# c as the tail of the tap row, turned to a column by a TensorE product

## What was changed

c stands behind the taps of k in one input row of 640 numbers, which one load brings to partition 0. A TensorE product of its last 128 numbers with a single one writes c as a column of PSUM bank 0; ScalarE and VectorE read it there. The load of c is gone. One warming product fewer runs ahead, and the product of c stands ahead of the product of the taps.

```diff
-WARM = (12, 2, 12)
-
-TAP_BANKS = (3, 5, 4)
+WARM = (11, 2, 12)
+
+TAP_BANK = 5
...
-        c_vector, tap_row = sb("c_vector", 1), prod
-        repeated_taps = lambda k: bank[TAP_BANKS[k]].rearrange("p (t d) -> p t d", t=TAPS)
+        c_vector, rows = bank[0][:, 4:5], prod
+        repeated_taps = bank[TAP_BANK].rearrange("p (t d) -> p t d", t=TAPS)
...
-                def repeat_taps(k):
-                    n = TAPS * D
-                    pe.wait_ge(s("tap_row_loaded"), 16)
-                    pe.matmul(bank[TAP_BANKS[k]], constants[0:1, 0:P], tap_row[0:1, n * k:n * k + n], start=True, stop=True).then_inc(s("taps_repeated"), 1)
-
-                repeat_taps(1)
+                pe.wait_ge(s("rows_loaded"), 16)
+                pe.matmul(c_vector, rows[0:1, TAPS * D:TAPS * D + D], constants[0:1, 0:1], start=True, stop=True).then_inc(s("c_turned"), 1)
+                pe.matmul(bank[TAP_BANK], constants[0:1, 0:P], rows[0:1, 0:TAPS * D], start=True, stop=True).then_inc(s("taps_repeated"), 1)
...
-                act.dma_start(tap_row[0:1, TAPS * D:2 * TAPS * D], a["taps"][:, TAPS * D:2 * TAPS * D]).then_inc(s("tap_row_loaded"), 16)
-                act.dma_start(c_vector[:], a["c"]).then_inc(s("c_loaded"), 16)
+                act.dma_start(rows[0:1, 0:TAPS * D + D], a["rows"]).then_inc(s("rows_loaded"), 16)
...
-                act.wait_ge(s("c_loaded"), 16)
-                act.activation(silu[:, 1:2], c_vector[:], ACT.Exp, scale=-1.0).then_inc(s("c_exp"), 1)
+                act.wait_ge(s("c_turned"), 1)
+                act.activation(silu[:, 1:2], c_vector, ACT.Exp, scale=-1.0).then_inc(s("c_exp"), 1)
...
-                        dve.tensor_tensor(silu[:, 0:1], silu[:, 3:4], c_vector[:], ALU.mult).then_inc(s("silu_ready"), 1)
+                        dve.tensor_tensor(silu[:, 0:1], silu[:, 3:4], c_vector, ALU.mult).then_inc(s("silu_ready"), 1)
```

More of the change, by code:

```diff
@@ L1151, in _ @@
                 dve.wait_ge(s("taps_repeated"), 1)
-                dve.tensor_tensor(wtap4[:, 1], bc(wqkv[:, 1], 1, TAPS), repeated_taps(1), ALU.mult).then_inc(s("wtap1_ready"), 1)
+                dve.tensor_tensor(wtap4[:, 1], bc(wqkv[:, 1], 1, TAPS), repeated_taps, ALU.mult).then_inc(s("wtap1_ready"), 1)
                 dve.wait_ge(s("v_inputs_loaded"), 32)
@@ L1550, in arrange @@
         xb = np.ascontiguousarray(f["attn_hidden_states"][b].reshape(NT, P, D).transpose(1, 0, 2))
-        cores.append(dict(shared, first=first, x=xb, c=np.ascontiguousarray(f["c"][b][:, None])))
+        cores.append(dict(shared, first=first, x=xb, rows=np.concatenate([taps[:, TAPS * D:2 * TAPS * D], f["c"][b][None]], axis=1)))
     return cores
```

## The program it belongs to

```python
mod = (_silu(L0_c) @ L0_wmod).reshape(L0_c.shape[0], 6, 1, -1)
sa, ca, ga, sb, cb, gb = (mod[:, 0], mod[:, 1], ...)
h = _layernorm(x, axis=-1) * (1 + ca) + sa
...
q = _short_conv(hidden_states @ Wq.T, qconv_w)
k = _short_conv(hidden_states @ Wk.T, kconv_w)
v = _short_conv(hidden_states @ Wv.T, vconv_w)
```

## Baseline

| | us |
|---|---|
| time, median of 2 runs | 136.54 (136.29 to 136.79) |
| the profiled execution's own time | 134.93 |
| span of its slowest core (core 4) | 133.1 |
| TensorE busy in that span | 97.5 |
| VectorE busy | 89.0 |
| ScalarE busy | 56.6 |
| GpSimd busy | 43.6 |

### Its profile

How to read it: one execution, slowest core, us unless ns; L and a number is a source line. 1 busy time by engine, 2 the same in 40 slices (tenths; PEclk the granted TensorE clock), 3 DMA queues, 4 the chain that set the end, 5 groups by cost and what they waited for, 6 DMA issues and landing times.

```text
span 133.1 us, 4104 instructions; the slowest of 8 cores (131.0 to 133.1 us)
## 1 busy us (share of the span) xinstructions
PE 97.5 (73%) x1693; PEld 71.9 (54%) x1694; DVE 89.0 (67%) x308; ACT 56.6 (43%) x135; POOL 43.6 (33%) x78
## 2 busy tenths in 40 slices
PE   6979999992444677394495799654268789699993
PEld 6948754571443556272373486444146659535672
DVE  0550699999999663218948848785759795961641
ACT  3170401791001343261482386377341424289940
POOL 5031430007998988999910000000000820000000
PEclk9995999999555555555555555555555776999998
DMA  3789999629100000000000011170330000000011
GB/s 115 124 145 230 260 218 252 167 40 202 39 5 0 5 5 7 0 7 0 5 0 5 2 39 42 42 158 17 75 76 0 2 0 5 0 0 0 5 39 39
DMA packets 12132, 7.90 MB, mean 59 GB/s; under 512 B 8593, under 2 KB 11505, under 8 KB 11890
## 3 DMA queue, kind: packets, MB, share of 16 engines
q1 hardware_dynamic: 11824, 7.52, 24.9%
q10 hardware_dynamic: 290, 0.13, 0.3%
HBM read 6.34 MB, written 1.34 MB: 58 GB/s over the span
## 4 chain that ended last, share of the span: by engine, by line
PE 42%; DVE 29%; DMA 11%; issue 9%; ACT 5%; SPq 1%; ACTq 1%; DVEq 0%
DMA shared<-v_padded 4%; DMA c_vector<-in_c 4%; PE psum L686 4%; PE psum L514 4%; DVE mx_tile L1370 4%; PE psum L613 3%; PE psum L557 3%; PE psum L588 3%; PE psum L623 3%; DMA v_padded<-paths 3%; PE psum L710 2%; PE psum L760 2%; PE psum L791 2%; DVE prod L1298 2%; PE psum L784 2%
## 5 line engine op out<-in xcount | busy, mean ns | idle before, releaser
L1117 POOL TENSOR_TENSOR base<-h,fourth 128x512 f32<-128x512 f32 x1 | 1.3, 1267 | 36.5 <-DVE h L1337 36.5
L477 PE MATMUL psum<-constants 128*128 128x128 f32 x62 | 10.2, 332 | 1.1 <-POOL constants L1036 1.1
L1370 DVE TENSOR_REDUCE mx_tile<-psum 128x2 f32<-128x512 f32 (+4 forms) x16 | 9.9, 648 | 1.1 <-PE psum L710 1.1
L477 PEld LDWEIGHTS psum<-constants 128*128 128x128 f32 x62 | 9.6, 244 | 1.6 <-POOL constants L1036 1.1
L557 PE MATMUL psum<-shared 96*32 96x16 f32 x256 | 4.1, 215 | 8.0 <-DMA shared<-v_padded 4.3
L710 PE MATMUL psum<-early 96*128 96x128 bf16 (+3 forms) x41 | 6.8, 292 | 3.5 <-DVE mx_tile L1370 2.2
L1018 ACT ACTIVATE shared<-psum 128x512 f32<-128x512 f32 (+1 forms) x16 | 8.2, 570 | 1.3 <-remote 0.8
L363 ACT ACT_TABLE_LOAD x6 | 7.7, 1283 | 2.2 <-issue 2.1
L597 PE MATMUL psum<-uC,kC 32*32 32x32 f32 x120 | 5.2, 245 | 4.5 <-DVE uC L1238 3.4
L557 PEld LDWEIGHTS psum<-shared 96*32 96x32 f32 x256 | 3.8, 155 | 8.3 <-issue 8.3
L1238 DVE TENSOR_TENSOR uC<-WU,psum 128x32 f32<-128x32 f32 x15 | 2.7, 177 | 7.1 <-PE psum L588 7.1
(11 more groups left out here) (251 smaller groups left out, 282.5 us busy)
## 6 DMA issues: line engine op xcount, KB each, us to landing
shared<-in_toep SPq DMA_DIRECT2D x1, 1536.0 KB, 14.1
fourth<-in_fourth SPq DMA_DIRECT2D x1, 1098.0 KB, 15.7
shared<-v_padded SPq DMA_DIRECT2D x1, 768.0 KB, 5.4
third<-in_third SPq DMA_DIRECT2D x1, 711.5 KB, 12.6
early<-qk_slots SPq DMA_DIRECT2D x3, 192.0 KB, 3.4
early<-in_taps SPq DMA_DIRECT2D x2, 256.0 KB, 8.2
qk_slots<-parts SPq DMA_DIRECT2D x4, 96.0 KB, 1.9
v_padded<-paths SPq DMA_DIRECT2D x4, 64.0 KB, 2.9
```

The lines of the kernel that those rows point to most:

```text
L477: pe.matmul(bank[to][:, 3 * P:], constants[:, 0:P], constants[:, 0:P], start=True, stop=True)
L1370: dve.tensor_reduce(mx3[:, t - 1, ns[0]:ns[-1] + 1], bank[MAX_BANKS[i]][:, 0:keys * len(ns)].rearrange("p (m k) -> p m k", k=keys), AX, AL ...
```

## A guess before measuring

Core 4, the slowest, was taken as bound at its start by c's load. Its gain of 0.8 us plus perhaps 1 us from the clock, 1.8 us, would show as only 0.3 to 0.5 us: 136.1 us, range 135.0 to 137.0.

## On the chip

Run time went up by 0.87%.

| | before | changed |
|---|---|---|
| median time | 136.34 us (133.5 to 137.75, 26 runs) | 136.07 us (134.82 to 137.08, 27 runs) |
| ratio of the runs compared | | 1.0087, 95% interval 1.0051 to 1.0122 |
| profiled execution: time, span of its slowest core | 134.93, 133.1 (core 4) | 135.93, 134.1 (core 5) |

Medians and ratio point to opposite sides, because the ratio compares only runs within 1.5% of the fastest of the same kernel: one run of before at 133.5 us leaves 7 of its 26 runs, with a mean of 134.71 us, while nearly all runs of the changed kernel stay in. The kernel before, run against itself, later gave a ratio of 0.9921 (0.9855 to 0.9987), so a ratio alone can be 0.8% off; the changed kernel, timed once more, gave 0.9968 (0.9932 to 1.0003). So the time is unchanged within about 1%: 0.3 us faster by the medians, up to 0.9% slower by the ratio.

The account below looks back on a forecast made before the run.

Parts of the forecast that it names:

- The wait for c: Start of core 4: c's load takes 5.41 us, modulation products begin only at 8.10; removing it starts them 0.8 us earlier.
- c is a column at about 6.1, the Exp starts at about 6.2: Start of core 4: with c from the tap row, silu is ready at about 7.0, modulation products start at 7.3.
- The other cores as fixed numbers: Cores 1, 2 and 7 stay at 132.8, 132.6, 132.4 us against 133.1, so only 0.3 to 0.5 us shows.
- the dropped warming product as 0.43 us saved: TensorE's start: one of twelve warming products goes, 0.43 us each; a product of one column comes in, about 0.15 us.
- Idle time as the cause of the half clock: Cores idling over half a microsecond before modulation ran next products at clock 0.50 to 0.61; core 4 may regain 1 us.
- The counter-case: Row lands later than the shortened warming, TensorE idles longer, more cores at half clock for k products: 137.5 us.

## Afterwards

### Why the prediction was wrong

The predicted 136.1 us stands beside a measured 136.07 us by luck, as the gain behind it is not established: 136.34 to 136.07 us by the medians, a ratio of 1.0087 (1.0051 to 1.0122) by the runs compared, and 0.9968 (0.9932 to 1.0003) when the same pair was run again. The forecast sum was 1.8 us on the one core whose c came late and 0.3 to 0.5 us in the time.

**The main cause.** The change removed one sort of long core and put another in its place, so the time stayed. Among cores with a mean granted clock of 0.685 or more, which leaves out those held at 0.81 for long stretches, the share with a span above 133.6 us was 17% in the kernel before (65 of 380) and 18% in the changed one (56 of 316).

- *Cores that waited.* On one traced core of the kernel before c landed so late that the Exp started at 7.48 us; TensorE idled for 1.44 us, ran the k products at a granted clock of 0.50 and had k complete at 16.70 us. The core took 135.3 us, with a mean clock of 0.695. Long cores with a mean clock of 0.685 to 0.699 are 41 of 380 in the kernel before, but 5 of 316 in the changed one, and 2 of 80 when the wait for c alone is taken away.
- *Cores whose clock rose late.* On one traced core of the changed kernel the tap product took 2.05 us against 1.10 on another, the modulation products began at 8.52 us against 7.32, and k was complete at 16.1 us. The core took 134.1 us, with a mean clock of 0.730. Long cores with a mean clock of 0.71 or more are 7 of 380 in the kernel before and 43 of 316 in the changed one. With one warming product fewer and nothing else changed they are 14 of 76, so it is the shortened warming, not c's new way in, that makes them.

Since a run has eight cores, 24 of 28 runs of the changed kernel held at least one long core and took 135.56 us or more, while the four that held none took 134.82 to 135.25 us. On the one chip that timed both kernels, the first sort went from 15 of 168 cores to 3 of 96 and the second from 5 of 168 to 10 of 96. Sorting the long cores by their mean clock is an inference: one long core of the first sort and three of the second were traced, and a quarter of the long cores before (17 of 65) lie between the two.

**The wait for c: right on core 4, and worth something.** The prediction read the 5.41 us load off the slowest core's chain and put the modulation products of that core at 7.3 us; they came at 7.32. With that wait taken away altogether from the kernel before, the mean span of such a core fell by 0.47 us (132.53 to 132.06), though no gain in the time was established (136.32 and 136.56 us, ratio 0.9969, 0.9923 to 1.0016). The changed kernel kept none of it: 132.61 us beside 132.53. In seven of the eight profiled cores of the kernel before c had landed in time for an Exp at 5.75 to 6.40 us.

**"c is a column at about 6.1, the Exp starts at about 6.2": a gain taken for one core, a loss for most.** This was the prediction's start for core 4. In the changed kernel c can't be turned before TensorE is through its warming, and the Exp starts at 6.54 us in the median of the cores, against 6.00 before. The modulation products start at 7.44 against 7.28. The new product also stands ahead of the tap product. The prediction priced it at 0.15 us; its two passes took 0.38 to 0.58 us and held the tap product back by 0.25 to 0.45 us, on one core from 6.51 to 6.96. The dropped warming product was to pay for it with 0.43 us.

**The other cores as fixed numbers, and the dropped warming product as 0.43 us saved: the step that failed.** The prediction priced the shorter warming at nothing but its own length, as long as the row came in time, and took the seven other spans of one execution (132.8, 132.6, 132.4, ...) as what would remain when core 4 was mended. They are drawn anew in every run, because the moment at which TensorE's clock rises is. In the profiled execution of before the twelve warming products ended between 5.4 and 6.5 us from core to core, with the same 1.65 us for the first six passes on each. The Trainium skill, "TensorE: Matmul & The Clock Gate", section "What's actually happening", has the activity monitor free-running, so that "it doesn't reset when your kernel starts"; the spread over cores agrees. The time is the maximum of eight draws, and mending one core takes out one bad draw only. What the shorter warming did to the others is the second sort of long core above: from 7 of 380 cores to 43 of 316.

**Idle time as the cause of the half clock: not needed for it.** The prediction tied the granted clock of 0.50 to 0.61 in the k products to over half a microsecond of idle time ahead of the modulation products, and expected about 1 us back on core 4. Core 4 of the changed kernel has no idle time there and the dip is still in its windows (length, PE busy, clock, DMA share, GB/s):

```profile
7.50:9.00 1.50, 1.36 (x13) 1.00 1.10 103
9.00:11.00 2.00, 2.00 (x6) 0.57 0.89 158
11.00:13.00 2.00, 2.00 (x7) 0.57 1.07 324
13.00:16.00 3.00, 3.00 (x108) 1.00 1.05 238
```

Its k products took 5.38 us, as slow as the 5.22 before. Of the 1.8 us only 0.8 came. No core of this execution idled there, and yet three of eight (2, 4 and 7) took 5.37 us for the k products. What else lowers the clock there stays open. The prediction also had the idle time of other cores grow with the shorter warming; it did only where c was still loaded, to 0.58 to 1.03 us on four of eight cores.

**The counter-case.** The prediction's way to the other side named more cores at the lower clock through shortened warming, at 137.5 us, but wanted the row to land late for it. The row didn't: the c product starts at 5.09 to 6.09 us, on every core right behind the last warming passes. Shortening alone was enough, and its price was under 1%.

**More warming is no cure.** With three products more in the changed kernel the time rose to 137.74 us beside 137.2 us for the kernel before (ratio 1.0114, 1.0050 to 1.0179), in part because more cores were held at 0.81 (42 of 80 with a mean clock under 0.685, against 124 of 336). One core had its clock raised in time, a tap product of 1.10 us, and still started the modulation at 8.56 us, because taps and c queue behind the warming. What stays open is a layout in which the warming doesn't stand in front of them; it wasn't tried. What the clock's rise hangs on isn't shown either.

### What to carry to other kernels

A wait on the chain of one execution's slowest core is worth the difference to the next slowest kind of core, over many runs; price it first by taking the wait away whole, and look at what the replacement costs the cores that didn't wait. When cores are sorted by a mean, check on traces what the cut leaves out: here a cut of the mean clock at 0.699 in place of 0.685 would drop the very cores that waited. Work moved onto an engine that is busy with filler work starts when the filler ends: look at where that engine's queue stands, not only at whether it has spare time later. Filler that raises a clock is part of the path's timing; cutting it by one piece can change how often the clock rises in time.

### What the runs showed of the hardware that wasn't expected

- The same program started on eight cores gets its faster TensorE clock at different moments, so that twelve products take from 4.3 to 5.4 us, and in some cores the rise comes only in the middle of the k products: core 5 of the changed kernel took 0.63 us for a k pass until 12.8 us and 0.38 us after 13.7 us.
- The clock column doesn't show this first level. It reads 1.00 for core 5 while the passes take the longer time (windows: length, PE busy, clock, DMA share, GB/s):

```profile
9.00:11.00 2.00, 2.00 (x11) 1.00 0.85 126
11.00:13.00 2.00, 2.00 (x7) 1.00 0.98 305
13.00:16.00 3.00, 3.00 (x14) 1.00 1.06 269
```

  At the start of a kernel the durations of equal instructions are the measure of the clock: 1.06 against 0.61 us for four passes of 128 columns.
- A product with a single output column isn't free: 0.38 us for its two passes with the faster clock, 0.58 us with the slower, and it moved the next product by 0.25 to 0.45 us.
- A granted clock of 0.81 was seen on chips 2 and 10, from the end of the k products on. In the four executions that had such cores they came in pairs (cores 2 and 3; 4 and 5; 0 and 1, 4 and 5; 2 and 3, 6 and 7), while from 16 to 30 us the two other cores of the die read 1.00 each time. The share of cores with a mean clock under 0.685 was 124 of 336 for the kernel before on chip 2, where its median was 137.2 us, and 16 of 184 on chip 10, with 136.3 us.
